# Reciprocals of the softmax sums reach their heads' partitions through memory instead of through selection matmuls, in the second self-attention

**Profile.** One profiled execution on the slowest core, in us unless ns is written; L12 is line 12 of the kernel. 1 busy time (PEld: TensorE's weight loads), 2 busy tenths in 40 slices (PEclk: granted clock), 3 DMA queues, 4 the chain that ended last, 5 costly groups with the idle time before them and its releaser, 6 DMA issues. The chain is left out here.

```text
span 3107.6 us, 55503 instructions
## 1 busy us (share of the span) xinstructions
PE 2417.4 (78%) x18951; PEld 1695.0 (55%) x18990; DVE 1767.6 (57%) x4808; ACT 981.8 (32%) x1745; POOL 650.6 (21%) x1126
## 2 busy tenths in 40 slices
PE   3777777995999588888769888788971229999947
PEld 1333335774666255555557666676751127777732
DVE  3444445655444455565336665475659975555559
ACT  1222222332222255555433332403322223333321
POOL 3222221001000244443331111531102320000010
PEclk9888888985999699999979999998975559999969
DMA  3000000000000000000000000000000000000000
GB/s 104 1 0 0 0 1 1 0 0 1 0 0 0 24 2 0 0 0 1 1 10 1 0 0 1 1 27 1 0 1 0 0 0 1 0 0 0 1 0 27
DMA packets 12084, 16.10 MB, mean 5 GB/s; under 512 B 2641, under 2 KB 7953, under 8 KB 11857
## 3 DMA queue, kind: packets, MB, share of 16 engines
q1 hardware_dynamic: 11984, 14.81, 1.5%
HBM read 12.71 MB, written 2.10 MB: 5 GB/s over the span
## 5 line engine op out<-in xcount | busy, mean ns | idle before, releaser
L672 DVE TENSOR_REDUCE own_top<-own_estimate 128x2 bf16<-128x512 f32 x256 | 165.7, 692 | 181.7 <-PE own_estimate L914 179.4
L150 POOL TENSOR_SCALAR veps<-mv 128x2 f32<-128x2 f32 x160 | 35.6, 222 | 1043.8 <-DVE mv L185 1042.6
L1434 PE MATMUL second_bank<-second_qT,second_kT 128*128 128x256 f32 x768 | 234.6, 401 | 0.0
L1448 PEld LDWEIGHTS second_bank<-second_V,second_prob 128*128 128x128 f32 x1536 | 190.7, 191 | 36.9 <-ACT second_prob L1328 14.2
L1448 PE MATMUL second_bank<-second_V,second_prob 128*128 128x66 f32 (+2 forms) x1536 | 203.4, 272 | 3.0 <-DVE second_osb L1172 1.4
L1328 ACT ACTIVATE second_prob<-second_bank 128x512 f32<-128x512 f32 x192 | 114.6, 597 | 278.8 <-PE second_bank L1434 278.8
L308 DVE TENSOR_REDUCE own_top<-own_estimate 128x2 bf16<-128x512 f32 (+1 forms) x192 | 123.7, 686 | 116.8 <-PE own_estimate L489 114.5
L1156 DVE TENSOR_REDUCE second_negmax<-second_bank 128x8 f32<-128x512 f32 x192 | 127.5, 687 | 61.4 <-PE second_bank L1410 40.2
L152 POOL TENSOR_TENSOR rstd<-veps,minus_half 128x2 f32<-128x2 f32 x192 | 143.5, 748 | 16.1
L422 ACT ACTIVATE own_prob<-own_scores 128x1024 f32<-128x1024 f32 x96 | 93.0, 1021 | 162.9 <-PE own_scores L513 162.9
L1434 PEld LDWEIGHTS second_bank<-second_qT,second_kT 128*128 128x128 f32 x768 | 123.1, 202 | 30.2 <-issue 4.7
(11 more groups left out here) (395 smaller groups left out, 5931.2 us busy)
## 6 DMA issues: line engine op xcount, KB each, us to landing
out_x<-X SPq DMA_DIRECT2D x16, 128.0 KB, 1.8
row_tile<-in_rows SPq DMA_DIRECT2D x1, 1728.0 KB, 13.8
weights_first<-in_L_w SPq DMA_DIRECT2D x3, 512.0 KB, 5.4
weights_first<-in_L_w SPq DMA_DIRECT2D x2, 256.0 KB, 4.7
weights_second<-in_L_w SPq DMA_DIRECT2D x2, 256.0 KB, 2.8
A<-in_L_q SPq DMA_DIRECT2D x1, 512.0 KB, 4.5
A<-in_L_o SPq DMA_DIRECT2D x1, 512.0 KB, 6.4
XA<-in_L_w SPq DMA_DIRECT2D x1, 512.0 KB, 6.5
```

What stands on the lines that cost most here:

```text
L672: dve.tensor_reduce(top[:, :, 2 * (i % 2) + b, i // 2], two_groups(MX[b]), AX_X, ALU.max, negate=True).then_inc(free, 1)
L1434: last = pe.matmul(out, g.kmask[p][:, j * P:(j + 1) * P], qT[p][:, j * NO // PAIRS, :], start=False, stop=True)
L1448: last = pe.matmul(O[qt][:, (j % PU) * w:(j % PU + 1) * w], g.prob[e % 3][:, i * T + qt * P:i * T + (qt + 1) * P], V[p][:, j, :, :].rearra ...
```

**Starting point.**

- median of 3 runs: 3108.93 us (3107.56 to 3120.47)
- the profiled execution: its own time: 3109.3 us
- its span: 3107.6 us
- mean granted TensorE clock: 0.876 of full speed
- busy: TensorE matmul: 2417.4 us (78%)
- busy: VectorE: 1767.6 us (57%)
- busy: ScalarE: 981.8 us (32%)
- busy: GpSimd: 650.6 us (21%)
- stretch 1145 to 1300 us, in the stage: TensorE, VectorE busy: 136.52 and 89.89 of 155 us, granted clock 1.00
- stretch 1300 to 1400 us, in the stage: TensorE, VectorE busy: 87.61 and 60.33 of 100 us, granted clock 1.00
- reciprocals of the stage (L677): 16, the first at 1101.6 us, the last at 1506.4 us

**Computes.**

```python
H, D, C1 = 16, 32, 128
xn = _ln(x, g, b); yn = _ln(x, g2, b2)
q = einsum('bsc,hcd->bhsd', xn, wq); k = einsum('btc,hcd->bhtd', yn, wk); v = einsum('btc,hcd->bhtd', yn, wv)
a = softmax(einsum('bhsd,bhtd->bhst', q, k) * D ** (-0.5), axis=-1)
a = a * (arange(t)[None, :] > arange(s)[:, None])
o = einsum('bhst,bhtd->bhsd', a, v)
x_out = x + concat_heads(o) @ li1_w + li1_b
```

**Patch.** The reciprocals `rec` (128 partitions x 256, 128 KB) are written to a scratch array in memory by one transfer; after that has landed, four transfers read it back, one for each strip of 32 partitions, each reading the row of each of its four heads with a broadcast to 32 partitions (4 x 128 KB), into a new array `recs`. SyncE issues them. `spread` and its selection array are gone from TensorE. VectorE's `normalise` reads `recs` in place of two PSUM banks and comes after `scale`, two blocks later than before. TensorE's order changes: `weigh(n, 0)` comes after `scores(n, 2)` and piece 4 and waits until `normalise(n-1)` has read `osb`; `out(n-1)` comes after `weigh(n, 1)`, and piece 5 before it.

```diff
@@ -613,15 +613,15 @@
     STRIPS = [slice(SLOT * i, SLOT * (i + 1)) for i in range(4)]
     NEX = 2 * G
     f = ring([(e, 0) for e in ("k0", "q0", "k1", "q1", "v0", "v1")] + [(e, 1) for e in ("k0", "q0", "k1", "q1")],
-             [("v0", 1), ("v1", 1), ("r1", -1), ("out", -1), ("k0", 2), ("q0", 2), ("k1", 2), ("q1", 2)])
+             [("v0", 1), ("v1", 1), ("out", -1), ("k0", 2), ("q0", 2), ("k1", 2), ("q1", 2)])
     pieces0 = [(f"e{i}", 0) for i in range(8)]
     pieces = [(f"e{i}", 1) for i in range(8)]
     m0 = ring([("x", 0), ("x", 1)] + pieces0, pieces[:4] + [("x", 2)] + pieces[4:])
     m1 = ring(pieces0 + [("shift", 0)], pieces + [("shift", 1)])
-    h = ring([], [("w3", -1), ("r0", -1), ("w0", 0), ("w1", 0), ("w2", 0)])
+    h = ring([], [("w3", -1), ("w0", 0), ("w1", 0), ("w2", 0)])
     with ExitStack() as ctx:
         s = sem_space(nc, ctx, name, LN_SEMS + " f_full f_free m0_full m0_free m1_full m1_free h_full h_free scores_ready "
-                      "exp_done masked low_ready recip_done heads_normed ones_ready bias_added summed")
+                      "exp_done masked low_ready recip_done heads_normed ones_ready bias_added summed stored fetched")
 
         def a(what, shape, dt=F32):
             return ctx.enter_context(nc.sbuf_tensor(f"{name}_{what}", shape, dt))
@@ -637,15 +637,31 @@
         top = a("top", [P, NT, 4, SLOT], BF16)
         shiftT = [a(f"shiftT{p}", [P, T], BF16) for p in range(2)]
         osb, total, rec = a("osb", [P, G, 512]), a("total", [P, T]), a("rec", [P, T])
-        oT = a("oT", [P, G, T])
+        oT, recs = a("oT", [P, G, T]), a("recs", [P, G, T])
+        scratch = nc.dram_tensor(f"{name}_recips", (2, P, T), F32).ap()
         ones_at = a("ones_at", [P, G, SLOT])
-        lane_sel, strip_row, spread_to = a("lane_sel", [P, G, P], BF16), a("strip_row", [P, SLOT]), a("spread_to", [P, G, P])
+        lane_sel, strip_row = a("lane_sel", [P, G, P], BF16), a("strip_row", [P, SLOT])
         SC = ctx.enter_context(nc.psum_tensor(f"{name}_scores", [P, 4, 512], F32))
         MX = [ctx.enter_context(nc.psum_tensor(f"{name}_estimate{i}", [P, 512], F32)) for i in range(2)]
         O = ctx.enter_context(nc.psum_tensor(f"{name}_heads", [P, 512], F32))
         F = ctx.enter_context(nc.psum_tensor(f"{name}_front", [P, 512], F32))
         block = ctx.enter_context(nc.Block())
-        load_later(block, cfg)
+
+        @block.sync
+        def _(sp):
+            def through_memory(n, p):
+                wait_apart(sp, s.recip_done, n + 1)
+                sp.dma_start(scratch[p], rec[:, :]).then_inc(s.stored, 16)
+                wait_apart(sp, s.stored, 16 * (n + 1))
+                if has(n, -1):
+                    wait_apart(sp, s.heads_normed, 2 * n)
+                for i in range(4):
+                    src = scratch[p][SLOT * i:SLOT * (i + 1), :].rearrange("(g r) q -> g r q", r=8)[:, 0, :]
+                    sp.dma_start(recs[STRIPS[i], :, :], src.partition_broadcast(SLOT)).then_inc(s.fetched, 16)
+
+            for dst, src, sem in cfg.loads:
+                sp.dma_start(dst, src).then_inc(sem, 16)
+            per_batch(sp, lambda: None, through_memory)
 
         def two_groups(bank):
             return bank[:, :].rearrange("p (g q) -> p g q", g=2)
@@ -657,9 +673,6 @@
             dve.wait_ge(s.ones_ready, 1)
             for gr in range(G):
                 dve.memset(ones_at[:, gr, 8 * gr:8 * gr + 8], 1.0)
-            for gr in range(G):
-                dve.tensor_copy(spread_to[:, gr, :].rearrange("p (i d) -> p i d", i=4),
-                                g.ident[:, 8 * gr::SLOT].unsqueeze(2).to_broadcast([P, 4, SLOT]))
             dve.tensor_reduce(strip_row[:, :], g.ident[:, :].rearrange("p (i r) -> p r i", i=4), AX_X, ALU.add
                               ).then_inc(s.ones_ready, 1)
             dve.wait_ge(s.ones_ready, 2)
@@ -674,15 +687,14 @@
 
             def reciprocal(n):
                 dve.wait_ge(s.summed, 3 * (n + 1))
+                wait(dve, s.stored, 16 * n)
                 dve.reciprocal(rec[:, :], total[:, :]).then_inc(s.recip_done, 1)
 
             def normalise(n):
-                dve.wait_ge(s.h_full, h("r0", n) + 1)
-                dve.tensor_tensor(out=oT[:, 0:2, :], in0=two_groups(O), in1=osb[:, 0:2, 0:T], op=ALU.mult
-                                  ).then_inc(s.h_free, 1)
-                dve.wait_ge(s.f_full, f("r1", n) + 1)
-                dve.tensor_tensor(out=oT[:, 2:4, :], in0=two_groups(F), in1=osb[:, 2:4, 0:T], op=ALU.mult
-                                  ).then_inc(s.f_free, 1)
+                dve.wait_ge(s.fetched, 64 * (n + 1))
+                for half in range(2):
+                    dve.tensor_tensor(out=oT[:, 2 * half:2 * half + 2, :], in0=recs[:, 2 * half:2 * half + 2, :],
+                                      in1=osb[:, 2 * half:2 * half + 2, 0:T], op=ALU.mult).then_inc(s.heads_normed, 1)
 
             def final(n, p):
                 dve.wait_ge(s.f_full, f("out", n) + 1)
@@ -709,12 +721,12 @@
                 if nx:
                     piece(n + 1, 2)
                 gather()
-                if last:
-                    normalise(n - 1)
                 if nx:
                     piece(n + 1, 3)
                 centre()
                 scale()
+                if last:
+                    normalise(n - 1)
                 if nx:
                     piece(n + 1, 4)
                 gather2()
@@ -943,6 +955,8 @@
                 pr = prob[gr % 2]
                 pe.wait_ge(s.exp_done, NEX * n + 2 * (gr + 1))
                 wait(pe, s.h_free, h(f"w{gr}", n))
+                if gr == 0:
+                    wait(pe, s.heads_normed, 2 * n)
                 for t in range(NT):
                     for i in range(4):
                         pe.matmul(O[STRIPS[i], T:2 * T], ones_at[:, gr, :], pr[:, i, t * T:(t + 1) * T],
@@ -957,19 +971,8 @@
                                        start=False, stop=(q == 1), skip_group_check=True)
                 mm.then_inc(s.h_full, 1)
 
-            def spread(n, half):
-                if half == 0:
-                    pe.wait_ge(s.recip_done, n + 1)
-                bank, full, free, order = ((O, s.h_full, s.h_free, h), (F, s.f_full, s.f_free, f))[half]
-                wait(pe, free, order(f"r{half}", n))
-                for k in range(2):
-                    mm = pe.matmul(bank[:, k * T:(k + 1) * T], spread_to[:, 2 * half + k, :], rec[:, :],
-                                   start=True, stop=True)
-                mm.then_inc(full, 1)
-
             def out(n):
-                pe.wait_ge(s.h_free, h("r0", n) + 1)
-                pe.wait_ge(s.f_free, f("r1", n) + 1)
+                pe.wait_ge(s.heads_normed, 2 * (n + 1))
                 wait(pe, s.f_free, f("out", n))
                 for t in range(NT):
                     for k in range(G):
@@ -1004,22 +1007,19 @@
                 scores(n, 1, p)
                 if nx:
                     piece(n + 1, 2, 1 - p)
-                if last:
-                    spread(n - 1, 0)
-                    spread(n - 1, 1)
                 if nx:
                     piece(n + 1, 3, 1 - p)
                 if nx2:
                     transposed(n + 2, p)
+                scores(n, 2, p)
+                if nx:
+                    piece(n + 1, 4, 1 - p)
                 weigh(n, 0, p)
-                scores(n, 2, p)
-                if nx:
-                    piece(n + 1, 4, 1 - p)
+                if nx:
+                    piece(n + 1, 5, 1 - p)
+                weigh(n, 1, p)
                 if last:
                     out(n - 1)
-                weigh(n, 1, p)
-                if nx:
-                    piece(n + 1, 5, 1 - p)
                 scores(n, 3, p)
                 if nx2:
                     project(n + 2, "k", 0)
@@ -1039,8 +1039,6 @@
 
             def epilogue():
                 weigh(B - 1, 3, 1)
-                spread(B - 1, 0)
-                spread(B - 1, 1)
                 out(B - 1)
 
             per_batch(pe, prologue, body, epilogue)
```

More of the change, by code:

```diff
@@ L1013, in body @@
                     transposed(n + 2, p)
-                weigh(n, 0, p)
                 scores(n, 2, p)
@@ L1017, in body @@
                     piece(n + 1, 4, 1 - p)
+                weigh(n, 0, p)
+                if nx:
+                    piece(n + 1, 5, 1 - p)
+                weigh(n, 1, p)
                 if last:
                     out(n - 1)
-                weigh(n, 1, p)
-                if nx:
-                    piece(n + 1, 5, 1 - p)
                 scores(n, 3, p)
```

**Predicted.** It took TensorE as the pace, made to wait by the round trip through memory: 2.7 us for each of 15 bodies, 40 us, plus 4 us for the last sequence, giving 3153 us, range 3127 to 3185.

**After the run.** Change in run time: +4.4%.

The kernel after took 3250.53 us (median of 4 runs, 3248.74 to 3253.59), beside 3112.35 us for the kernel before in the same runs: a ratio of 1.0441, with a 95% interval of 1.0424 to 1.0457. That is 138 us slower. The forecast was 3153 us, with 3185 us as its upper bound.

The account below looks back on a forecast made before the run.

Parts of the forecast that it names:

- TensorE paces the stage, and the first weighing will wait for the multiplies: TensorE busy nearly nine tenths of each body at full clock; `weigh(n, 0)` waits for the multiplies, idling almost 3 us.
- Of the 1.9 us of selection matmuls only 1.2 come free, and they are spent ahead of the wait: Removing `spread`'s four matmuls frees about 1.2 of 1.9 us, since piece 3 needs VectorE to have reduced piece 2.
- The store lands after 1.8 us: The 128 KB store of the reciprocals to memory, after the reciprocal ends at 1328.05, takes 1.8 us to land.
- The four reads take 4 us: Four parallel 128 KB reads, estimated between store (1.8 us) and 512 KB load (5.4 us); `recs` complete near 1334.4.
- Behind the multiplies 5.7 us pass until scores 3: Multiplies end near 1335.8; `weigh` 0, piece 5, `weigh` 1 and `out` follow on TensorE; scores 3 starts near 1341.5.
- 2.7 us a body, 40 us in 15: Loss taken for each of 15 bodies, 40 us in all; with slower transfers 4 us a body.
- The last sequence costs 4 us: The last sequence, whose transfers have nothing beside them, was given a loss of 4 us.
- The forecast's own terms gave 2.3: Scores 3 starts near 1341.5 in place of 1339.18, 2.3 us later, with no slack behind it.

**Why the forecast had the direction and not the size.**

The main cause of the 138 us is the round trip of the reciprocals through memory, which stands open in TensorE's line: with the transfers alone left out the kernel took 3146.58 us, 104 us less. At least 25 of the 138 us are TensorE's clock, which stands at 0.50 through the wait and up to 3 us behind it: with the wait filled by matmuls of constants the kernel took 3225.06 us. Another 15 us are the new order (3129.04 us for the kernel before with that order alone, ratio 1.0048), and the 17.5 us between that run and the one without transfers go with taking the selection matmuls away and reading the reciprocals in place, at a granted clock of 0.90 in place of 1.00. That the missing matmuls are what lowers the clock there is likely, and not shown. Together 15, 17.5 and 104 make 136.5 us; the rest is the difference between the two times of the kernel before, 3112.35 us beside the kernel after and 3114.35 us beside these runs.

Point by point:
- *TensorE paces the stage, and the first weighing will wait for the multiplies.* Right. It waited 91 us in 15 bodies, 6.1 us on average, where the forecast had almost 3.
- *Of the 1.9 us of selection matmuls only 1.2 come free, and they are spent ahead of the wait.* Right: the transposes behind the next matmuls in the line (piece 3 of the next sequence's estimates) started 4.4 us after the reciprocal's start in place of 5.6. But the step put the clock at nothing. Where the selection matmuls stood TensorE now waits 1.48 us for VectorE, and with neither matmuls nor transfers the kernel was 17.5 us slower than with the matmuls kept in the same order.
- *The store lands after 1.8 us.* Right, 1.7 us.
- *The four reads take 4 us.* This step failed. From the first issue to the start of the multiplies it took 7.7 us (1325.05 to 1332.76). SyncE needs 1.73 us to issue the four, but the data start within the first us of it and come at 83 GB/s up to 1332.3 us, where the store's 128 KB moved at 247 GB/s. The estimate was put between a store of 128 KB and one load of 512 KB, which has four times the bytes of one read and just those of the four together; neither is a broadcast of 512 pieces of 1 KB, and the four together took longer than the 5.4 us of the load. So the multiplies ended 12.7 us after the reciprocal's start and not 9.5: 3.2 us a body.
- *Behind the multiplies 5.7 us pass until scores 3.* It was 7.85 us. All lengths were taken from a kernel whose clock stood at 1.00, but TensorE went into the 6 us stop and came out of it at the half clock, 0.50. With the stop filled by matmuls, at full clock, it needed 6.4, so 1.5 us of the 2.1 are the clock. Another 0.4 us is the second weighing's wait for ScalarE to copy the first one's heads, which the new order puts closer together. This is the second missed term, 2.1 us a body.
- *2.7 us a body, 40 us in 15.* The forecast's own terms gave 2.3, and 2.7 was taken. With the two missed ones it is 2.3 + 3.2 + 2.1 = 7.6 us, and 7.7 was measured from reciprocal to scores 3 in this body (20.6 less 12.9). On average over the first 13 bodies, a body lost 8.1 us. That 2.7 was taken where the terms gave 2.3 is not worked out in the forecast.
- *The last sequence costs 4 us.* The projection there came 12.4 us after the start of the last reciprocal, in place of 4.7: 7.7 us. The two bodies ahead of it lost more than the others (9.5 and 12.6 us), for they have less to do beside the wait; the forecast took all 15 as equal.

That the wait costs more than the traffic is shown by the kernel in which two dependences were taken off it: with the copies of the heads held twice and piece 4 reduced ahead of the multiplies it took 3180.38 us, with the same transfers. With the first of these alone it was 3240.36 us, because VectorE's queue held the next step behind the same wait. Of the first 13 bodies of the 3180.38 us kernel 5 took 30.0 to 30.2 us, within 1 us of the 29.2 us of the kernel before with the new order alone, which has no transfers there. The Trainium skill's page "DMA: Bandwidth & Descriptors", in "Rules for kernel authors", says to issue a transfer early and wait on its semaphore late; these runs agree, with 70 us between two places of the same wait. The Trainium skill's page "TensorE: Matmul & The Clock Gate", in "Part 1: The HAM clock gate", says that the array's default state is throttled and activity releases it; the trace agrees with 0.50 granted in the idle 6 us and 1.07 us in place of 1.94 for the first weighing once the idle time was filled. The clock did not wait for the long stop, though: it was 0.74 in the last 2 us of work ahead of it, after two shorter waits of 1.48 and 0.83 us.

Left open: why the reads come at 83 to 87 GB/s. Cutting them by group of heads over all 128 partitions left the time at 3251.4 us, but that cut seems also to have spread each read over 4 DMA engines in place of 16 (the DMA share was 0.25, and 4 short packets in place of 16 went with each read), so it doesn't clear the number of partitions. The few rows that are each read 32 times, the size of the pieces and the path from the memory were not told apart either.

**What to carry to other kernels.**

A way round a few matmuls leaves the bottleneck engine free but can make it wait: count from the producer's end to the consumer's start, and compare it with the work that can really run in between, on each in-order queue that passes the wait. A wait has to be moved on every queue at once; freeing TensorE's while VectorE's still held the next step gave 10 us, freeing both gave 70. When two things change at once in a test, such as the partitions a transfer writes and the DMA engines it runs on, an unchanged time clears neither. And when a forecast puts a stop of several microseconds into TensorE's line, the matmuls behind it must not be priced at the full clock.

**What the runs showed of the hardware.**

- A broadcast read of 16 rows of 1 KB into 128 partitions, 512 KB in four transfers, moved at 83 to 87 GB/s in the two bodies looked at, and took 7.7 us to be usable. A window in the middle of one body's reads in the kernel after:
```profile
DMA packets 499, 0.45 MB, mean 87 GB/s; under 512 B 57, under 2 KB 499, under 8 KB 499
```
- The same 512 KB came at 85 GB/s with a DMA share of 0.25 and 4 short packets for each read, and at 83 GB/s with a share of 0.41 and 16 of them.
- The storing transfer of 128 KB moved at 247 GB/s in the half us that its data took, and landed after 1.7 us; issuing one transfer took SyncE 0.34 us for the store and about 0.43 us for each read. The stretch of the store's data:
```profile
1324.00:1324.53 0.53, 0.06 (x2) 0.09 (x4) 0.53 (x3) 0.53 (x1) 0.00 (x0) 1.00 0.73 247
```
- Fewer matmuls went with more time: without the selection matmuls and without transfers the granted clock in the stage was 0.90 and 0.91, with the matmuls 1.00, at 17.5 us less time. No run separates the matmuls from the place the reciprocals are read from.
- In one body of the kernel after, the granted clock was 1.00 from 1321 to 1326 us, while TensorE waited twice for VectorE (1.48 and 0.83 us), 0.74 in the 2 us of work after that, and 0.50 in the 6 us stop behind it.
